# Two-layer block, attention and routed experts: one more block's router inside the last attention steps, scatters and sums by halves

### What is the reference?

```python
def _L1_attn_ref(x, qkv_w, qkv_b, fc_w, fc_b):          # 16 heads of 8
    qkv = (jnp.einsum('bnd,ed->bne', x, qkv_w) + qkv_b).reshape(b, n, H, 3 * HD)
    ...
    attn = jax.nn.softmax(jnp.einsum('bhqd,bhkd->bhqk', q, k) * SCALE, axis=-1)
    out = jnp.einsum('bhqk,bhkd->bhqd', attn, v)
    return jnp.einsum('bnd,ed->bne', out, fc_w) + fc_b + x

def _L1_ffn_ref(inputs, rw1, rb1, rw2, rb2, W1, b1, W2, b2):
    score = jax.nn.relu(xf @ rw1 + rb1) @ rw2 + rb2     # the router, 128 -> 512 -> 8
    _, topi = jax.lax.top_k(score, TOP_K)               # two of eight
    ...
    gate = jax.nn.softmax(jnp.where(mask, score, -jnp.inf), axis=-1)
    for e in range(N_EXPERTS):
        h = jax.nn.relu(xf @ W1[e] + b1[e])
        y = h @ W2[e] + b2[e]
        out = out + gate[:, e:e + 1] * y

h = _layernorm(x) * (1 + ca) + sa;  x = x + ga * _L1_attn_ref(h, ...)
h = _layernorm(x) * (1 + cb) + sb;  x = x + gb * _L1_ffn_ref(h, ...)
```

### What was edited?

- `tail` is packed closer: three fillers fewer, and the four quarters of block 2's router and the turning of its scores are in it. The scores, the picks and the scatters of block 2 stay behind the steps. Block 0's four quarters all use bank 2.
- The relus of block 2's router and the copy of its parts go from ScalarE to VectorE, and VectorE's list is reordered.
- Three experts' weights, not five, are fetched ahead of the first gathers; the fourth and fifth follow behind their gathers.
- An expert tile's second product has a bank for each half (for all tiles), where it had a bank for each of two tiles; each half is scaled and scattered for itself.
- At the end Pool adds the second row of blocks 0 to 2; VectorE adds that of block 3 with its gate, without ScalarE. Block 3 is stored before block 2.

```diff
--- before.py
+++ after.py
@@ -74,7 +74,7 @@
 sc_ready sc_part rw2_ready sc_read pick_step picked gate_exp gate_step prod_made place_ready placed slot_ready sent count_ready tab_step b1_step y_scaled
 gtT_ready gtT_copied b2_ready base_ready w_in0 w_in1 w_in2 w_in3 w_in4 read_in0 read_in1
 read_in2 read_in3 read_in4 w1_hi w1_lo gT_ready gh_ready hh_ready gl_ready eh_ready eh_copied ey_ready target_ready scaled added0 added1
-first_added out_ready out_done""".split()
+first_added second_added out_ready out_done""".split()
 
 
 def adaln_pair(nc, x_in, consts_in, mods_in, spectral_in, ffn_in, attn_in, moe_in, out):
@@ -332,7 +332,9 @@
         last_turn = 1 - first_turn
 
         def rh_bank(tb, fb):
-            return (6, 4, 5, 7)[fb] if tb == 3 else (2, first_turn)[fb % 2]
+            if tb == 3:
+                return (6, 4, 5, 7)[fb]
+            return (2, first_turn)[tb and fb % 2]
 
         def part_bank(tb):
             return 6 if tb == 3 else 2
@@ -343,11 +345,12 @@
         def fc_bank(b):
             return (2, last_turn, last_turn, 7)[b]
 
-        tail = (("heads", 0), None, ("fc", 0), ("heads", 1), None, ("fc", 1), ("heads", 2), None, ("fc", 2), None,
-                ("turn_z", 0), None, None, None, ("router", 0, 0), ("router", 0, 1), None, ("router", 0, 2), None,
-                ("router", 0, 3), None, ("scores_turned", 0), ("turn_z", 1), None, ("scores", 0), None,
-                ("router", 1, 0), ("router", 1, 1), None, ("router", 1, 2), None, ("router", 1, 3), None, None,
-                ("scores_turned", 1), ("turn_z", 2), None, None, ("scores", 1), None)
+        tail = (("heads", 0), ("fc", 0), ("heads", 1), None, ("fc", 1), ("heads", 2), None, ("turn_z", 0), ("fc", 2),
+                None, ("router", 0, 0), None, ("router", 0, 1), None, ("router", 0, 2), None, ("router", 0, 3),
+                ("turn_z", 1), ("scores_turned", 0), None, ("scores", 0), ("router", 1, 0), ("router", 1, 1), None,
+                ("router", 1, 2), None, ("router", 1, 3), None, ("scores_turned", 1), ("turn_z", 2), None,
+                ("scores", 1), None, ("router", 2, 0), ("router", 2, 1), None, ("router", 2, 2), ("router", 2, 3),
+                None, ("scores_turned", 2))
 
         reads = [sum(t[0] != "rows" for t in turns[:i + 1]) for i in range(len(turns))]
 
@@ -445,7 +448,7 @@
             def expert_weights(i):
                 e = sp.value_load(expert[0:1, i:i + 1], min_val=0, max_val=EXP - 1)
                 if i > 4:
-                    sp.wait_ge(sem.ey_ready, i - 4)
+                    sp.wait_ge(sem.ey_ready, 2 * (i - 4))
                 sp.dma_start(w[:, i % 5, :, :], experts[:, :, bass.ds(e * FF, FF)]).then_inc(w_in[i % 5], 16)
 
             def row_of(i):
@@ -453,10 +456,10 @@
 
             def rows_in(i, r):
                 if i > 4:
-                    sp.wait_ge(sem.scaled, i - 4)
+                    sp.wait_ge(sem.scaled, 2 * (i - 4))
                 sp.dma_start(gz[:, i % 5, :, :], pairs[bass.ds(r * P, P), :, :]).then_inc(read_in[i % 5], 16)
 
-            for i in range(5):
+            for i in range(3):
                 expert_weights(i)
             first = [row_of(i) for i in range(3)]
             sp.wait_ge(sem.sent, 16 * 2 * NT)
@@ -464,8 +467,7 @@
                 rows_in(i, first[i])
             for i in range(3, TILES):
                 rows_in(i, row_of(i))
-                if i > 4:
-                    expert_weights(i)
+                expert_weights(i)
 
             outputs = yk.rearrange("(c p t) d -> p c t d", c=2, t=NT)
             sp.wait_ge(added[0], 32 * ((TILES + 1) // 2))
@@ -473,8 +475,11 @@
             for b in range(TB):
                 sp.dma_start(yin[:, :, 4 * b:4 * b + 4, :], outputs[:, :, 4 * b:4 * b + 4, :]).then_inc(read_in[b], 16)
             out_tiles = out.rearrange("(t p) d -> p t d", p=P)
-            for b in range(TB):
-                sp.wait_ge(sem.out_ready, b + 1)
+            for b in (0, 1, 3, 2):
+                if b == 3:
+                    sp.wait_ge(sem.second_added, 4)
+                else:
+                    sp.wait_ge(sem.out_ready, b + 1)
                 sp.dma_start(out_tiles[:, 4 * b:4 * b + 4, :], x[:, 4 * b:4 * b + 4, :]).then_inc(sem.out_done, 16)
             sp.wait_ge(sem.out_done, 16 * TB)
 
@@ -603,10 +608,14 @@
 
             for i in range(TILES):
                 pool.wait_ge(sem.target_ready, i + 1)
-                pool.wait_ge(sem.scaled, i + 1)
                 for q in range(2):
+                    pool.wait_ge(sem.scaled, 2 * i + q + 1)
                     pool.indirect_dma_start(yk[:, :], bass.IndirectOffsetOnAxis(target[:, i % 2, q:q + 1], 0), ye[:, i % 2, q, :], None,
                                             bounds_check=2 * TOK - 1, oob_is_err=False).then_inc(added[i % 2], 16)
+            for b in range(3):
+                pool.wait_ge(sem.first_added, 4 * b + 4)
+                pool.wait_ge(sem.y_scaled, 4 * b + 4)
+                pool.tensor_tensor(x[:, cols(b, 4), :], x[:, cols(b, 4), :], yin[:, 1, cols(b, 4), :], ALU.add).then_inc(sem.out_ready, 1)
 
 
         @block_.scalar
@@ -824,23 +833,18 @@
             act.activation(U[:, :], bank(6), ACT.Copy).then_inc(sem.u_copied, 1)
             act.activation(idle_s[:, 0:1], cw["ones"][:, 0:1], ACT.Sqrt).then_inc(sem.tables, 1)
 
-            def relu(tb, fb):
-                act.wait_ge(sem.rh_ready, 4 * tb + fb + 1)
-                act.activation(rh[:, tb % 2, fb, :], bank(rh_bank(tb, fb)), ACT.Relu, bias=mw["rb1"][:, fb:fb + 1]) \
-                   .then_inc(sem.rh_copied, 1)
-
-            act.wait_ge(sem.sc_part, 1)
-            for fb in range(FB):
-                relu(2, fb)
+
             ln_std(3, 12)
-            act.wait_ge(sem.sc_part, 3)
-            act.wait_ge(sem.sc_ready, 2)
-            act.activation(partT[:, :], bank(part_bank(2)), ACT.Copy).then_inc(sem.rh_copied, 1)
             act.wait_ge(sem.zT_ready, TB * 3)
             act.activation(hT[:, 512 * 3:512 * 4], bank(first_turn), ACT.Identity, bias=modv[:, 9:10], scale=cv[:, 3:4]) \
                .then_inc(sem.hT_ready, 1)
+            act.wait_ge(sem.sc_part, 2)
             for fb in range(FB):
-                relu(3, fb)
+                act.wait_ge(sem.rh_ready, 13 + fb)
+                if fb == 0:
+                    act.wait_ge(sem.rh_copied, 15)
+                act.activation(rh[:, 1, fb, :], bank(rh_bank(3, fb)), ACT.Relu, bias=mw["rb1"][:, fb:fb + 1]) \
+                   .then_inc(sem.rh_copied, 1)
 
             def modulate(i):
                 act.wait_ge(sem.gT_ready, i + 1)
@@ -857,7 +861,7 @@
                 if i == 0:
                     act.wait_ge(sem.b1_step, 3)
                 if i > 1:
-                    act.wait_ge(sem.ey_ready, i - 1)
+                    act.wait_ge(sem.ey_ready, 2 * (i - 1))
                 for fb in range(FB):
                     act.wait_ge(sem.eh_ready, 4 * i + fb + 1)
                     act.activation(eh[:, i % 2, fb, :], up_bank(fb)[:, 0:SLOTS], ACT.Relu, bias=b1[:, i, fb:fb + 1]) \
@@ -1192,8 +1196,8 @@
                     pe.wait_ge(sem.oT_copied, 3)
                 elif b == 1:
                     pe.wait_ge(sem.bank_read, turn_read("turn", 15))
-                if 0 < b:
-                    pe.wait_ge(sem.rh_copied, 5 * b - 1)
+                elif b == 2:
+                    pe.wait_ge(sem.rh_copied, 9)
                 for i in range(4):
                     last = pe.transpose(ps[:, first_turn, i * P:i * P + P], zx[:, 4 * b + i, 0, 0:P], ident)
                 last.then_inc(sem.zT_ready, 1)
@@ -1202,12 +1206,12 @@
 
                 pe.wait_ge(sem.weight_split, 7)
                 pe.wait_ge(sem.hT_second, TB + tb + 1)
-                if tb < 3 and fb > 1:
+                if tb == 0 and fb:
+                    pe.wait_ge(sem.rh_copied, fb)
+                elif tb < 3 and fb > 1:
                     pe.wait_ge(sem.rh_copied, 5 * tb + fb - 1)
                 elif tb and fb == 0:
                     pe.wait_ge(sem.rh_copied, 5 * tb)
-                elif tb == 0 and fb == 1:
-                    pe.wait_ge(sem.bank_read, turn_read("turn", 15))
                 three(bank(rh_bank(tb, fb)), both(rw1_, every, slice(fb * P, fb * P + P)), both(hT1, every, cols(tb, 512)),
                       True, True).then_inc(sem.rh_ready, 1)
 
@@ -1347,23 +1351,16 @@
                 for half in range(2):
                     values(s, half)
             places(0)
-            router(2, 0)
             turn_outputs(16)
             places(1)
             heads(3)
-            router(2, 1)
+            router_scores(2)
             fc(3)
-            router(2, 2)
-            router(2, 3)
-            scores_turned(2)
             pe.wait_ge(sem.rh_copied, 14)
             turn_z(3)
-            router_scores(2)
-            router(3, 0)
-            router(3, 1)
+            for fb in range(FB):
+                router(3, fb)
             places(2)
-            router(3, 2)
```

(48 more changed lines are left out.)

### What did one profiled run look like?

How to read it: one execution, slowest core, us unless ns; L and a number is a source line. 1 busy time by engine, 2 the same in 40 slices (tenths; PEclk the granted TensorE clock), 3 DMA queues, 4 the chain that set the end, 5 groups by cost and what they waited for, 6 DMA issues and landing times.

```text
span 1081.2 us, 20835 instructions
## 1 busy us (share of the span) xinstructions
PE 996.5 (92%) x8261; PEld 525.5 (49%) x8261; DVE 838.8 (78%) x1216; ACT 789.2 (73%) x1525; POOL 177.4 (16%) x225
## 2 busy tenths in 40 slices
PE   3888999989999999999999999999999999759994
PEld 3645777863433333333333333333333343529994
DVE  4677442268889999999999999999999965544554
ACT  1565743357588999999899999999999977407663
POOL 1002300017470000000000000000010000563552
PEclk9999999999999999999999999999999999889997
DMA  8000000000000011101101110110100000144653
GB/s 300 1 1 0 1 1 0 1 1 1 0 2 2 10 24 32 32 2 32 33 2 31 32 32 2 32 32 2 32 2 3 1 2 1 36 159 137 206 179 125
DMA packets 35952, 41.18 MB, mean 38 GB/s; under 512 B 2924, under 2 KB 27119, under 8 KB 35472
## 3 DMA queue, kind: packets, MB, share of 16 engines
q1 hardware_dynamic: 33072, 32.83, 10.8%
q0 software_dynamic: 2496, 4.27, 1.1%
q10 hardware_dynamic: 288, 2.76, 0.7%
HBM read 25.36 MB, written 15.15 MB: 37 GB/s over the span
## 4 chain that ended last, share of the span: by engine, by line
DVE 52%; PE 37%; issue 4%; ACT 2%; POOL 2%; DMA 2%; POOLq 0%; SPq 0%; DVEq 0%; ACTq 0%
DVE mx L1734 47%; PE ps L1015 5%; PE ps L1017 4%; PE ps L1016 4%; PE ps L1427 4%; PE ps L1090 3%; PE ps L1287 3%; PE ps L1143 3%; PE ps L1112 2%; POOL buf L601 2%; PE ps L1054 1%; DMA x<-x_in 1%; PE ps L997 1%; PE ps L944 1%; PE ps L1121 1%
## 5 line engine op out<-in xcount | busy, mean ns | idle before, releaser
L1734 DVE TENSOR_REDUCE mx<-ps 128x2 f32<-128x1024 f32 x512 | 586.1, 1214 | 20.7 <-PE ps L1112 20.6
L805 ACT ACTIVATE probs<-ps 128x512 f32<-128x512 f32 x1024 | 542.6, 597 | 59.3 <-PE ps L1287 49.7
L1143 PE MATMUL ps<-probs,V 128*16 128x256 f32 x4096 | 319.2, 384 | 7.9 <-ACT U L799 7.1
L1287 PE MATMUL ps<-Qb,Ks 32*128 32x512 f32 x1024 | 321.2, 495 | 0.1
L1112 PE MATMUL ps<-Ks,Qb 32*128 32x512 f32 x1024 | 254.3, 495 | 1.0 <-DVE mx L1734 0.7
L1287 PEld LDWEIGHTS ps<-Qb,Ks 32*128 32x128 f32 x1024 | 146.5, 181 | 211.4 <-issue 123.4
L1143 PEld LDWEIGHTS ps<-probs,V 128*16 128x16 f32 x4096 | 67.6, 94 | 135.0 <-issue 80.4
L1112 PEld LDWEIGHTS ps<-Ks,Qb 32*128 32x128 f32 x1024 | 94.8, 181 | 34.2 <-DVE mx L1734 18.6
L539 POOL TENSOR_SCALAR mhi<-mn 128x16 fp32r<-128x16 f32 x16 | 4.2, 261 | 419.4 <-DVE mn L1742 419.4
L863 ACT ACTIVATE eh<-ps,b 128x256 f32<-128x256 f32 x92 | 36.4, 475 | 26.3 <-PE ps L1017 26.1
L608 POOL DMA_INDIRECT yk<-ye,target x46 | 47.0, 1022 | 49.8 <-DVE ye L2061 42.8
(11 more groups left out here) (318 smaller groups left out, 1250.7 us busy)
## 6 DMA issues: line engine op xcount, KB each, us to landing
w<-moe_in SPq DMA_DIRECT2D x23, 512.0 KB, 3.7
buf<-zeros SPq DMA_DIRECT2D x11, 792.0 KB, 6.2
gz<-buf SPq DMA_DIRECT2D x23, 132.0 KB, 2.2
FW<-ffn_in SPq DMA_DIRECT2D x1, 2824.5 KB, 12.4
yin<-yk SPq DMA_DIRECT2D x4, 512.0 KB, 5.7
SW<-spectral_in ACTq DMA_DIRECT2D x1, 1479.5 KB, 9.4
DW<-mods_in ACTq DMA_DIRECT2D x1, 1219.0 KB, 6.0
x<-x_in SPq DMA_DIRECT2D x4, 256.0 KB, 10.9
```

Source lines behind the costliest of these rows:

```text
L805: act.activation(probs[:, 4 * ((s + 2) % 4) + g, :], score(n), ACT.Exp, scale=SCALE1) \
L1143: last = pe.matmul(ps[32 * g:32 * g + VW, 6, queries], V[:, kt, col:col + VW], probs[:, 4 * ((s + 2) % 4) + g, queries], start=(kt == 0 an ...
L1287: pe.matmul(score(n), Ks[rows, hg, kt * P:kt * P + P], Qb[rows, hg, :], start=True, stop=True).then_inc(sem.st_ready, 1)
L1734: dve.tensor_reduce(mx[:, k // 16 % 2, k % 16 // 4, k % 4, 2 * pair:2 * pair + 2], ps[:, at:at + 2, :], AX, ALU.max).then_inc(sem.bank_rea ...
```

### How long did it take before?

| | |
|---|---|
| time, median of 3 runs | 1081.43 us (1080.27 to 1087.82) |
| profiled execution: its time, its span | 1083.02 us, 1081.2 us |
| busy, share of the span | TensorE 92%, VectorE 78%, ScalarE 73%, Pool 16% |
| 863 to 873 us (attention, last 20 steps): busy of 10 us | TensorE 10.00, VectorE 6.26, ScalarE 7.01 |
| 893 to 903 us (the same) | TensorE 10.00, VectorE 4.59, ScalarE 7.17 |
| 950 to 960 us (scatters): busy of 10 us | TensorE 7.26, VectorE 4.73, Pool 7.65 |
| 975 to 1055 us (expert tiles): busy of 80 us | TensorE 78.16, VectorE 41.92, ScalarE 55.40, Pool 40.94 |
| fillers (`keep_warm`, 5 matmuls) | 0.41 us each |
| the last load of rows: issue, first block there | 1066.08 us, 1070.3 us |
| the last sum on VectorE | 1077.07 us, 0.69 us long |

### What did the forecast say?

TensorE was taken to bound the attention steps and expert tiles, Pool's scatters the stage between. Sum: 3.8 (router less fillers) + 0.5 (stalls) - 1.1 (halves) - 0.9 (shared sums) = +2.3 us, so 1083.7 us, range 1079.5 to 1088.5.

### What happened to the run time?

Run time went up by 0.73%.

The kernel after took 1090.51 us (median of 10 runs, 1088.35 to 1092.48) against 1081.56 us before (median of 10). The ratio is 1.0073, with a 95% interval of 1.0057 to 1.0090: 6 to 10 us slower. The profiled execution took 1089.87 us, its span is 1088.0 us.

The account below looks back on a forecast made before the run.

Parts of the forecast that it names:

- The router inside the attention steps: Attention steps: four quarters and one turning in (4.6 us), three fillers out (0.8 us), plus 0.5 to 1 us of stalls.
- the prediction's other side: TensorE's stalls in the old order, about 2 us, vanish and tail and gathers give 3 us: end at 1079.5 us.
- Pool's 32 scatters pass the delay on: Behind attention: the scatters start with its end, so the 3.8 us by which it ends later pass through.
- The shared last sums: At the end: sharing between Pool and VectorE saves some 0.9 us, as the loads of the rows set the pace.
- Pool's scatters "without a gap, 1.27 us each": Right behind the first slots: 32 scatters on Pool from 926.67 us, the last landed at 969.4 us.
- The start of the expert tiles: Behind the scatters: no term of its own; gathers start once the scatters have landed, tiles stay at 3.7 us.
- The tiles scattered by halves: At the end of the expert tiles: the last four scatters start at half a tile, about 1.1 us sooner.
- The three fetches: Ahead of the gathers: three instead of five change little, as gathers start as soon as the scatters have landed.

### Why was the prediction wrong?

The forecast was +2.3 us (1083.7 us, range to 1088.5); the kernel took 1090.51 us, 7.9 us over before by the ratio. The direction was right, the size was not, and the time is outside the range. The loss has two main causes: the router of one more block of 512 tokens (block 2), put into attention steps in which TensorE was full, cost 4.2 to 4.4 us; and Pool's share of the last sums cost 2.8 us at the end, by holding VectorE up and by Pool's own late end. The second was forecast as a gain, and it is the step that failed. Step by step:

**The router inside the attention steps: right.** The prediction put the router's work, less three fillers and plus stalls, at 4.3 us. The stretch from VectorE's last maxima to the first slots went from 62.6 to 66.8 us. With the router's part of the change alone it was 66.8 us too, and the kernel took 1087.98 us against 1082.22; with the closer order but the router left behind the steps it was 62.4 us, and the kernel took 1082.94 us against 1081.96. The router itself is thus 4.4 us, and the closer order -0.2 us; the 2 us of old stalls that, on the prediction's other side, would vanish with it did not. This is the first and larger half of the loss: work was moved from a place where nothing waited for it into one where TensorE is always busy. That Pool's 32 scatters pass the delay on was right too: they are a chain of 40 us that starts with the first slots.

**The shared last sums: wrong in sign.** The prediction took 0.9 us off, as if Pool and VectorE would work side by side. From the last load of rows to the end the kernel after takes 17.9 us, against 15.1 before: +2.8 us and not -0.9, an error of 3.7 us, the greatest in the sum; without it the kernel would have come to some 1087 us (1090.5 less 3.7), inside the range. That stretch does not depend on the rest: in the three traces with the shared sums it is 17.9 to 18.0 us (the whole change, the same with a longer filler, the shared sums alone), and in the four where Pool does nothing behind its scatters it is 14.3 to 15.3. The total of the kernel with the shared sums alone is less clear: 1085.20 us against 1082.22, but a ratio of 1.0012 with an interval from 0.9995 to 1.0028. The growth has two causes. The first is that the two engines hold each other up. The timeline of the kernel after:

```profile
1075.71 1.26 POOL L618 TENSOR_TENSOR x<-x,yin 128x512 f32<-128x512 f32 x1 [6.95 <-ACT yin L891]
...
1077.98 1.31 POOL L618 TENSOR_TENSOR x<-x,yin 128x512 f32<-128x512 f32 x1 [1.01 <-DVE x L2078]
...
1080.04 1.30 POOL L618 TENSOR_TENSOR x<-x,yin 128x512 f32<-128x512 f32 x1 [0.75 <-DVE x L2078]
```

And the gated sums on VectorE (line, how many: shortest, median, longest in ns), in the kernel before and in the kernel after:

```profile
L2074 DVE SCALAR_TENSOR_TENSOR x<-yin,gate,x x16: 342/345/351, 1070.3 to 1076.7; 128x128 f32<-128x128 f32 x16
```

```profile
L2078 DVE SCALAR_TENSOR_TENSOR x<-yin,gate,x x16: 337/340/1402, 1074.2 to 1081.7; 128x128 f32<-128x128 f32 x16
```

The first of them beside a sum of Pool's, in the timeline of the kernel after:

```profile
1075.71 1.40 DVE L2078 SCALAR_TENSOR_TENSOR x<-yin,gate,x 128x128 f32<-128x128 f32 x1 [0.35 <-DMA yin<-yk]
```

It starts with Pool's and ends just behind it; three such, at about 1.1 us over the normal, are 3.2 us. What VectorE handed over was four sums of 0.69 us, and it got four gated ones (1.13 us together) for the last of them, which saved it only 1.6 us. So it ended 13.0 us behind the last load, against 11.7 before, where the prediction had it sooner. Three sums of the same size on Pool, over unrelated data and with nobody waiting for them, added to the kernel before, made it 4.8 us slower and stretched VectorE's instructions in the same way (1.35 us). That shows it: in these sums VectorE and Pool exclude one another for whole instructions. The Trainium skill has this rule on the page "SBUF — State Buffer", section "Who interferes with whom": a VectorE instruction with two SBUF inputs and a GpSimd one that reads SBUF share a port pair as an exclusive lock. The trace agrees: 1.40 us for an instruction of 0.34 us beside one of 1.26 us.

The second cause is Pool's own end. Each engine closes the program with a wait (DRAIN). In the kernel after, Pool's and SyncE's (engine queue, ns, when it started):

```profile
L81 POOLq DRAIN  x1: 7812/7812/7812, 1080.0 to 1080.0; - x1
...
L81 SPq DRAIN  x1: 7/7/7, 1086.5 to 1086.5; - x1
```

SyncE is ready at 1086.5 us, with the last store landed, but Pool's closing wait lasts until 1087.8, 6.5 us behind its last sum: 1.3 us more. A write of eight zeros a partition on Pool, released by the last sum of the kernel before and otherwise without effect, made that kernel 4.3 us slower (1086.77 us against 1082.61), and the same write 6.7 us sooner cost nothing (1082.43 us). So of the 2.8 us, 1.5 are VectorE held up and the later stores, and 1.3 are Pool's end. With the last sums alone put back on VectorE, the rest of the change cost 3.9 us by the ratio (1086.75 us), and the stretch took 14.6 us.

**Pool's scatters "without a gap, 1.27 us each": nearly.** The chain of scatters took 41.3 us and not 40.4. Single scatters grew where VectorE was at an instruction with two inputs in SBUF. One takes 2.05 us and not 0.97 (kernel after, timeline):

```profile
963.04 1.45 DVE L2024 TENSOR_TENSOR b_parts<-own_expert,MW 128x736 f32<-128x736 f32 x1
963.30 2.05 POOL L606 DMA_INDIRECT buf<-zx,slot  x1 [0.30 <-issue]
```

In the kernel before the same product cost its scatter 0.52 us, since it had 0.63 us left to run:

```profile
961.90 1.49 DVE L2020 TENSOR_TENSOR b_parts<-own_expert,MW 128x736 f32<-128x736 f32 x1
...
962.76 1.49 POOL L601 DMA_INDIRECT buf<-zx,slot  x1 [0.31 <-issue]
```

The two kernels with only the sums changed had it at 2.07 us, too. In all ten traces a scatter starts while this product runs, and takes longer by what the product has left, less 0.1 us (0.35 us left cost 0.24, 1.22 us left cost 1.10). So this is a matter of how the two meet, some 0.5 us either way; four more scatters of the kernel after, beside the comparisons of blocks 2 and 3 and a product between them, took 0.5 us over 0.97 in sum.

**The start of the expert tiles: not in the sum.** The prediction passed over it. The stretch from the first gather (load of a tile's rows) to the first down product (a tile's second) grew by 0.85 us, in the kernel after as in the one with the router alone (0.8 us). The filler of TensorE ahead of it hangs on the first weights, which came only 1.1 us later, while the gathers came 3.7 us later. The filler took 6.0 us and not 4.6, which closed part of that gap. TensorE's first work on gathered rows, in the kernel before and in the kernel after (idle time ahead of it in brackets):

```profile
971.75 1.30 PE L1407 MATMUL ps<-CW,gz 128*128 128x128 f32 x4 [5.53 <-DMA gz<-buf]
```

```profile
975.45 1.14 PE L1404 MATMUL ps<-CW,gz 128*128 128x128 f32 x4 [6.62 <-DMA gz<-buf]
```

TensorE was idle 6.6 us and not 5.5, and the up products (a tile's first) ran at the low clock (0.21 us each, not 0.12) for 24 products and not for 15. With six more idle products in that filler the stretch fell to 8.7 us, and the granted clock from 977 to 985 us rose from 0.63 to 0.79. That makes idle time ahead of it the likely cause; the whole kernel did not show the gain (1089.62 us).

**The tiles scattered by halves: right at the last tiles, half of it in the whole stretch.** From the start of the last but one down product to the first of the last four scatters it was 3.2 us and is 2.2 us: 1.0 us, where 1.1 was forecast. From the first down product to the last load 0.5 us were left of it against the kernel before, and 0.9 us against the one with the router alone. Against the kernel before, 0.3 us went in the tiles ahead, as with the router alone (0.4), and 0.2 us between the last four scatters and the load; why is open. The three fetches were not tried by themselves; the tiles take 3.7 us each as before.

In sum: the router +4.2 (forecast +4.3), the scatters +0.9 and the start of the tiles +0.9 (forecast none), the halves -0.5 (forecast -1.1) and the last sums +2.8 (forecast -0.9) give +8.3 us.

### What carries over to other kernels?

Before work is moved into a phase, ask which engine is full there and who waits for the work where it stands now: TensorE was at 10.00 us in 10, block 2's slots were ready at 942.4 us behind the steps and wanted at 947.3, a slack of 4.9 us, so finishing them sooner gave nothing back, and the 4.4 us of the router came out as 4.4 us. Handing VectorE's element-wise work on SBUF data to Pool while VectorE goes on with two-input work is not parallel: each of Pool's instructions of 1.3 us cost VectorE 1.1 us, against the 0.69 us that it had needed itself. And Pool's last sum or write, even one of 0.10 us, should stand some 7 us or more ahead of the end, as its closing wait was over 6.5 us behind it. When a chain is delayed, look at what is timed by something else (here a filler that keeps TensorE's clock up), for it will no longer fit.

### What did the runs show of the hardware?

- VectorE and Pool hold each other up for whole instructions, also with no data in common: an instruction of 0.34 us took 1.35 to 1.40 us, and Pool's of 1.30 us took 1.77 us when VectorE's of 0.69 us had begun 0.04 us before it.
- Pool's closing wait is over 6.5 us behind its last instruction, in all six traces where that was a sum or a write (6.59 us from the start of a write of 0.10 us, 7.81 us from that of a sum of 1.30 us). In none of them did the kernel end before it; where nothing else was late, that cost 4.3 us (1086.77 us against 1082.61). Why it takes that long no run shows.
- The scatters that Pool issues are held up too: one that started with 1.19 us left of a VectorE product of two SBUF tensors took 1.08 us more, one with 0.63 us left 0.52 us more, one with 1.22 us left 1.10 us more; the other traces fall in line. The Trainium skill, on the same page and section, has tensor_tensor leave descriptor generation alone, and calls that inferred; these scatters differ from it, and the measurement decides. These scatters also read their row numbers from SBUF; whether that is what is held was not tried.
- In one trace out of ten the granted clock fell to 0.50, the lower of its two levels, for some 7 us (913.3 to 920.1 us) amid attention steps with TensorE always busy, and the stretch took 2.9 us more there. What set it off no run shows.
